# Value projections split amid the self scores, and the second key rotation amid the cross maxima, in a decoder layer

**Profile.** The page is one execution under the profiler, slowest core; times in us unless marked ns, Lnnn a source line. Parts: engine busy times, 40 slices in busy tenths (PEclk is TensorE's granted clock), DMA queues, the critical chain, the costliest instruction groups (busy, mean ns, idle before and its releaser), DMA issues.

```text
span 162.6 us, 3651 instructions; the slowest of 8 cores (158.2 to 162.6 us)
## 1 busy us (share of the span) xinstructions
PE 122.1 (75%) x1212; PEld 100.6 (62%) x1212; DVE 99.9 (61%) x203; ACT 69.5 (43%) x112; POOL 52.9 (33%) x62
## 2 busy tenths in 40 slices
PE   1999996979968943323852499758899999999940
PEld 1677764446766642323741386637799999999930
DVE  0419968914366888887997628765455573367552
ACT  1278696080728847730212962324712321524100
POOL 6136506061496742124690000011013340362311
PEclk9999997555999998555555559999999999999996
DMA  4994400693000157400000000000000000001001
GB/s 108 205 304 176 129 4 4 200 302 147 4 4 0 30 198 212 147 0 0 4 0 4 0 4 2 4 6 4 0 4 0 0 4 0 0 4 34 32 0 67
DMA packets 4449, 9.54 MB, mean 59 GB/s; under 512 B 1138, under 2 KB 2290, under 8 KB 4163
## 3 DMA queue, kind: packets, MB, share of 16 engines
q1 hardware_dynamic: 4208, 9.13, 18.4%
q10 hardware_dynamic: 191, 0.18, 0.6%
q0 software_dynamic: 32, 0.01, 0.0%
HBM read 8.18 MB, written 1.08 MB: 57 GB/s over the span
## 4 chain that ended last, share of the span: by engine, by line
PE 52%; DVE 19%; issue 13%; ACT 10%; DMA 1%; DVEq 1%; POOLq 0%; ACTq 0%; POOL 0%
DVE maxima L856 5%; PE max_scores L1115 5%; PE max_scores L1116 4%; PE max_scores L1117 4%; PE chain L1115 3%; PE chain L1132 3%; PE pv L1248 3%; PE chain L1117 3%; PE chain L1116 3%; ACT q_rows L618 3%; PE scores L1143 2%; PE max_scores L1199 2%; PE chain L1122 2%; DVE stream L897 2%; DVE stream L922 2%
## 5 line engine op out<-in xcount | busy, mean ns | idle before, releaser
L524 POOL TENSOR_TENSOR rstd<-rstd,minus_half 128x1 f32<-128x1 f32 x12 | 6.8, 564 | 56.1 <-DVE rstd L911 56.1
L856 DVE TENSOR_REDUCE maxima<-max_scores 128x8 f32<-128x512 f32 x23 | 15.1, 686 | 10.8 <-PE max_scores L1199 10.7
L648 ACT ACTIVATE probs<-scores 128x512 f32<-128x512 f32 x24 | 13.8, 594 | 14.0 <-PE scores L1229 13.5
L1248 PE MATMUL pv<-values,probs 128*64 128x64 f32 x384 | 16.9, 247 | 3.2 <-ACT probs L648 3.2
L1248 PEld LDWEIGHTS pv<-values,probs 128*64 128x64 f32 x384 | 15.5, 159 | 4.8 <-issue 4.5
L530 POOL TENSOR_TENSOR attn_w_then_hidden<-s_k,attn_w_then_hidden 128x512 fp32r<-128x512 f32 x7 | 9.0, 1292 | 15.3 <-ACT attn_w_then_hidden L689 15.3
L1199 PE MATMUL max_scores<-x_k,q 96*128 96x64 f16 x128 | 7.6, 221 | 6.1 <-DVE q L848 4.0
L1199 PEld LDWEIGHTS max_scores<-x_k,q 96*128 96x128 f16 x128 | 6.4, 117 | 7.8 <-issue 7.4
L689 ACT ACTIVATE attn_w_then_hidden<-s_k 128x512 fp32r<-128x512 f32 x8 | 5.1, 633 | 13.0 <-DVE s_k L944 13.0
L1229 PE MATMUL scores<-q,x_k 97*64 97x256 f16 x64 | 7.1, 322 | 3.1 <-DMA q<-maxima_t 2.8
L922 DVE TENSOR_SCALAR stream<-stream,mean_var,rstd 128x256 f32<-128x256 f32 x12 | 8.1, 684 | 1.9 <-POOL rstd L524 1.9
(11 more groups left out here) (185 smaller groups left out, 370.1 us busy)
## 6 DMA issues: line engine op xcount, KB each, us to landing
probs<-in_late_w SPq DMA_DIRECT2D x2, 512.0 KB, 7.2
q<-in_f_wg SPq DMA_DIRECT2D x1, 1024.0 KB, 8.1
q<-in_f_wu SPq DMA_DIRECT2D x1, 1024.0 KB, 10.7
probs<-in_f_wd SPq DMA_DIRECT2D x2, 512.0 KB, 5.2
x_k<-in_x_T SPq DMA_DIRECT2D x2, 256.0 KB, 5.5
stream<-in_x_tok SPq DMA_DIRECT2D x1, 512.0 KB, 10.0
cos_sin<-cos_sin_table SPq DMA_DIRECT2D x1, 512.0 KB, 4.2
k_split_parts<-k SPq DMA_DIRECT2D x4, 128.0 KB
```

Of the source, the lines that this page charges most:

```text
L648: nc.scalar.activation(PT[pr][:, bass.ts(x, 512)], psX[k % 2][:], ACT.Exp).then_inc(L.exp, 1)
L856: nc.vector.tensor_reduce(mx[t][:, bass.ts(m, 8)], max_banks(L, t)[m % len(max_banks(L, t))][:].rearrange("p (c k) -> p c k", k=SEQ), AX_X ...
L1248: last = nc.tensor.matmul(psO[pr][(h % 2) * SEQ:(h % 2 + 1) * SEQ, col:col + VW], PT[pr][:, bass.ts(h, SEQ)], vb(L, t)[:, pr, h * L.VS:h * ...
```

**Old kernel.**

- median of 3 runs: 163.11 us (163.09 to 164.81)
- profiled execution, its own time: 164.15 us
- its span, slowest core: 162.6 us (cores 158.2 to 162.6)
- busy: TensorE, VectorE, ScalarE, GpSimd: 122.1, 99.9, 69.5, 52.9 us
- mean granted TensorE clock of the slowest core: 0.844
- chain that ended last: PE 52%, DVE 19%, issue 13%, ACT 10%

**Task.**

```python
def attn(x):        # 16 heads of 16, E = 256, sequences of 64
    q, k, v = x @ Wq.T + bq, x @ Wk.T + bk, x @ Wv.T + bv
    scores = q @ k.T / 4, masked causally, + alibi
    return softmax(scores) @ v @ Wo.T + bo
def xattn(x, ctx):  # 32 heads of 8
    q = rope(x @ Wq); k, v = split(ctx @ Wkv); k = rope(k)
    return softmax(q @ k.T / sqrt(8)) @ v @ Wout + bout
def ffn(x):         # hidden 1024
    return (silu(x @ w_gate.T) * (x @ w_up.T)) @ w_down.T
x = layernorm(x + attn(x))
x = layernorm(x + xattn(x, ctx))
x = layernorm(x + ffn(x))
```

**Modification.** The projection of the raw values is split: half of tile 0's stays before the self maxima, the other half goes behind their transposition, and tile 1's goes behind the third score block. The rotations are renumbered as key 0, query 0, key 1, query 1; key 1 and query 1 are rotated amid and after the cross maxima of tile 0, and two of the four high row copies of the queries move from ScalarE to VectorE. The low halves of the up weights are split by GpSimd and no longer by VectorE. The down weights land in the buffer of the self keys when the self scores are done, and GpSimd splits them later. The cross projections move in TensorE's list, the cross scores and attention products are interleaved more finely with tile 1's maxima, and the last down products are ordered by half. Banks and waits follow.

```diff
-    s_raw = {"wq": cut(early[0], 0, EC, E), "wk": cut(early[0], 512, EC, E), "wv": cut(early[1], 0, EC, E)}
+    s_raw = {"wq": cut(early[0], 0, EC, E), "wk": cut(early[0], 512, EC, E), "wv": cut(early[1], 512, EC, E)}
...
-    wd_raw = [cut(late[i], 0, HID // P // 2, E) for i in range(2)]
+    wd_raw = [cut(K3[S][:, i], 0, HID // P // 2, E) for i in range(2)]
...
-        return (psJ, psM)[o][t]
+        return ((psJ[0], psM[0]), (psJ[1], psX[0]))[t][o]
...
-            if i == 0:
-                sw.wait(sp, "wo")
-                cw.wait(sp, "wk", "wv")
-            else:
-                cw.wait(sp, "wq", "wo")
+            sp.wait_ge(S.xscore, NT * S.STEPS)
...
-                                    cs[:, 0:1, bass.ts(u % NT, TOK)].to_broadcast([P, EC, TOK]),
+                                    cs[:, 0:1, bass.ts(u // 2, TOK)].to_broadcast([P, EC, TOK]),
...
         by_cos(0)
         inverse_deviation(S, 0, 0)
+        inverse_deviation(S, 0, 1)
         zero_values(C, 0)
-        inverse_deviation(S, 0, 1)
+        out_bias(C, 0)
         by_cos(1)
-        out_bias(C, 0)
         zero_values(C, 1)
-        by_cos(2)
         inverse_deviation(S, 1, 0)
         inverse_deviation(S, 1, 1)
-        pool.wait_ge(C.spread[1], len(C.spreads(1)))
+        pool.wait_ge(S.new, NT * NP)
+        fw.split_low(pool, nc.gpsimd, "wu", 0)
+        fw.split_low(pool, nc.gpsimd, "wu", 1)
+        by_cos(2)
+        out_bias(C, 1)
+        by_cos(3)
+        pool.wait_ge(C.spread[1], NT * len(C.spreads(1)))
         fw.split_low(pool, nc.gpsimd, "wd0")
         fw.split_low(pool, nc.gpsimd, "wd1")
-        out_bias(C, 1)
-        by_cos(3)
         inverse_deviation(C, 0, 0)
         inverse_deviation(C, 0, 1)
         inverse_deviation(C, 1, 0)
...
-            o, t = 1 - u // NT, u % NT
+            o, t = 1 - u % 2, u // 2
...
+            for i in range(QUADS // 2):
...
         high(1, 1, 1)
-        place_v_self(0)
         cw.split_high(act, "wk")
         cw.split_high(act, "wv")
         sw.split_high(act, "wo")
         third_copy(act, nc.scalar, S, 1, 1)
-        place_v_self(1)
+        place_v_self(0)
+        probs(S, 0, 0)
+        probs(S, 0, 1)
         cw.split_high(act, "wq")
         cw.split_high(act, "wo")
-        probs(S, 0, 0)
-        probs(S, 0, 1)
         probs(S, 0, 2)
+        place_v_self(1)
+        attn_high(S, 0, 0)
         probs(S, 0, 3)
         fw.split_high(act, "wg", 0)
-        attn_high(S, 0, 0)
         fw.split_high(act, "wg", 1)
         plain(0)
         attn_high(S, 0, 1)
-        plain(1)
-        fw.split_high(act, "wu", 0)
-        fw.split_high(act, "wu", 1)
         probs(S, 1, 0)
         probs(S, 1, 1)
+        probs(S, 1, 2)
         rot_high(0)
-        probs(S, 1, 2)
         probs(S, 1, 3)
         input_high(S, 0)
         place_v(0)
-        rot_high(1)
-        plain(2)
+        plain(1)
         attn_high(S, 1, 0)
         place_v(1)
-        fw.split_high(act, "wd0")
         attn_high(S, 1, 1)
-        rot_high(2)
+        rot_high(1)
         rows_high(0)
         spread_q(C, 0)
+        plain(2)
+        fw.split_high(act, "wu", 0)
+        fw.split_high(act, "wu", 1)
         input_high(S, 1)
+        rot_high(2)
+        fw.split_high(act, "wd0")
         fw.split_high(act, "wd1")
         plain(3)
+        probs(C, 0, 0)
+        probs(C, 0, 1)
+        probs(C, 0, 2)
         rot_high(3)
         rows_high(1)
-        probs(C, 0, 0)
-        probs(C, 0, 1)
-        spread_q(C, 1)
-        probs(C, 0, 2)
         probs(C, 0, 3)
         probs(C, 0, 4)
+        spread_q(C, 1)
         probs(C, 0, 5)
         probs(C, 0, 6)
+        attn_high(C, 0, 0)
         probs(C, 0, 7)
-        attn_high(C, 0, 0)
...
-        def rows_low(t):
+        def rows_dve(t):
 
             dve.wait_ge(C.lo[0], t + 1)
             wait_spread(dve, S, t)
             for i in range(QUADS):
                 nc.vector.tensor_copy(two_groups(rows(C, t, 0), 1, i),
                                       part16[0][t][quad(i), 1].rearrange("r c n -> r (c n)")).then_inc(C.rlo, 1)
+            for i in range(QUADS // 2, QUADS):
+                nc.vector.tensor_copy(two_groups(rows(C, t, 0), 0, i),
+                                      part16[0][t][quad(i), 0].rearrange("r c n -> r (c n)")).then_inc(C.rhi, 1)
 
         def spread_q(L, t):
...
-                dve.wait_ge(f_down, NP * JOBS * (t + 1) - (NP - 1 - pr if t == NT - 1 else 0))
+                dve.wait_ge(f_down, NP * JOBS * (t + 1) - (2 * (NP - 1 - pr) if t == NT - 1 else 0))
...
         spread_q(S, 1)
         maxima(S, 1, 0)
+        maxima(S, 1, 1)
         normalise(S, 0, 0)
-        maxima(S, 1, 1)
         attn_low(S, 0, 0)
-        normalise(S, 0, 1)
         maxima(S, 1, 2)
         maxima(S, 1, 3)
+        shifts(S, 1)
         add_residual(S, 0, 0)
-        shifts(S, 1)
+        normalise(S, 0, 1)
         statistics(S, 0, 0)
+        swapped(0)
         attn_low(S, 0, 1)
-        swapped(0)
         add_residual(S, 0, 1)
         statistics(S, 0, 1)
+        by_sin(0)
         normed(S, 0, 0)
-        by_sin(0)
         rotated(0)
         normed(S, 0, 1)
         rot_low(0)
-        swapped(1)
-        by_sin(1)
         input_low(S, 0)
-        rotated(1)
         normalise(S, 1, 0)
         normalise(S, 1, 1)
+        swapped(1)
+        attn_low(S, 1, 0)
+        by_sin(1)
+        add_residual(S, 1, 0)
+        rotated(1)
+        attn_low(S, 1, 1)
         rot_low(1)
-        attn_low(S, 1, 0)
-        swapped(2)
-        by_sin(2)
-        add_residual(S, 1, 0)
-        rotated(2)
+        rows_dve(0)
+        third_copy(dve, nc.vector, C, 0, 0)
         statistics(S, 1, 0)
-        attn_low(S, 1, 1)
-        rot_low(2)
-        rows_low(0)
-        third_copy(dve, nc.vector, C, 0, 0)
         spread_q(C, 0)
         add_residual(S, 1, 1)
         statistics(S, 1, 1)
@@ -1031,35 +1033,37 @@
         normed(S, 1, 1)
         maxima(C, 0, 1)
         input_low(S, 1)
-        fw.split_low(dve, nc.vector, "wu", 0)
         maxima(C, 0, 2)
         maxima(C, 0, 3)
-        fw.split_low(dve, nc.vector, "wu", 1)
+        swapped(2)
         maxima(C, 0, 4)
+        by_sin(2)
         maxima(C, 0, 5)
+        rotated(2)
+        rot_low(2)
         maxima(C, 0, 6)
         maxima(C, 0, 7)
+        shifts(C, 0)
         swapped(3)
-        shifts(C, 0)
         by_sin(3)
         rotated(3)
         rot_low(3)
-        rows_low(1)
+        rows_dve(1)
         third_copy(dve, nc.vector, C, 1, 0)
         spread_q(C, 1)
         maxima(C, 1, 0)
+        normalise(C, 0, 0)
         maxima(C, 1, 1)
         maxima(C, 1, 2)
         maxima(C, 1, 3)
+        attn_low(C, 0, 0)
         maxima(C, 1, 4)
         maxima(C, 1, 5)
+        add_residual(C, 0, 0)
         maxima(C, 1, 6)
         maxima(C, 1, 7)
-        normalise(C, 0, 0)
+        normalise(C, 0, 1)
         shifts(C, 1)
-        attn_low(C, 0, 0)
-        normalise(C, 0, 1)
-        add_residual(C, 0, 0)
         statistics(C, 0, 0)
...
-        def project_v_raw(t):
+        def project_v_raw(t, prs=range(NP)):
             pe.wait_ge(s_x[t], 16)
             pe.wait_ge(s_w["wv"], 16)
-            for pr in range(NP):
+            if t:
+                pe.wait_ge(S.exp, 2)
+            for pr in prs:
                 nc.tensor.matmul(value_bank[t][:, bass.ts(pr, E)], ones[0:1, 0:P], qkv_bias[0:1, 2], start=pr == 0, stop=False,
                                  skip_group_check=True)
                 for k in range(EC):
                     last = nc.tensor.matmul(value_bank[t][:, bass.ts(pr, E)], x_raw[t][:, k, bass.ts(pr, P)],
                                             s_raw["wv"][:, k], start=False, stop=k == EC - 1, skip_group_check=True)
-            last.then_inc(S.vproj, 1)
+            if NP - 1 in prs:
+                last.then_inc(S.vproj, 1)
 
         def project(t, o):
             cw.wait(pe, "wk" if o else "wq")
@@ -1151,7 +1158,10 @@
...
-                pe.wait_ge(S.mx, S.STEPS * NT)
+                if t:
+                    pe.wait_ge(S.exp, S.STEPS * NT)
+                else:
+                    pe.wait_ge(S.mx, S.STEPS * NT)
...
-            pe.wait_ge(C.plain, t + 1)
+            if t:
+                pe.wait_ge(S.mx, S.STEPS * NT)
+            else:
+                pe.wait_ge(C.plain, 1)
...
-            elif k == 1 and L is S and t == 0:
+                if L is C and t == 0:
+                    pe.wait_ge(C.plain, 3)
+            elif k == 3 and L is S and t == 0:
...
-        project_v_raw(0)
+        project_v_raw(0, [0])
         max_scores(S, 0, 0)
         max_scores(S, 0, 1)
         max_scores(S, 0, 2)
         max_scores(S, 0, 3)
         transpose_maxima(S, 0)
-        project_v_raw(1)
+        project_v_raw(0, [1])
         scores(S, 0, 0)
         scores(S, 0, 1)
         attend(S, 0, 0)
-        attend(S, 0, 1)
         max_scores(S, 1, 0)
         max_scores(S, 1, 1)
+        attend(S, 0, 1)
         scores(S, 0, 2)
```

(70 more changed lines are left out.)

**Forecast.** It took two in-order queues as the bound: TensorE around the raw value projections, then VectorE towards the cross maxima. 163.1 - 1.0 - 2.5 - 0.6 = 159.0 us, called 159.4 for unseen stalls; range 156.6 to 162.9.

**Effect.** Slower: a run takes 9.3% more time than it did.

The changed kernel takes 178.64 us (median of 4, 178.25 to 180.14) against 163.41 us for the kernel before on the same chip: a ratio of 1.093, interval 1.084 to 1.102. It is 15.2 us slower. In some executions one half of the chip shows a lower granted clock and the time is some per cent longer, whatever the kernel; ratios compare executions without that. The profiled execution took 180.14 us, with a span of 178.6 us on its slowest core (174.2 to 178.6 over the cores) and a mean granted TensorE clock of 0.802 there (0.844 before).

The account below looks back on a forecast made before the run.

Parts of the forecast that it names:

- Tile 0's second value half: Self part: moving this projection behind the first self maxima frees some 1.3 us, VectorE being busy until then anyway.
- The second raw value block: Self part: moved behind the third score block, most of its 6 us comes back; 1 us net gain counted.
- way to the other side: Self scores: block delays second tile's maxima and first attention output; 2 to 3 us lost, 164.5 us; over 1% slower 0.09.
- third rotation: Rotation said, in the slower case, to wait for GpSimd's two up-weight splits; within the 2 to 3 us lost there.
- The rotation ahead of the cross maxima: Before the first cross maximum product: two rotations instead of three, four instructions at 0.7 us, 2.8 us off VectorE.
- Tile 1's query: Cross part: its projection overlaps the shift row's transfer; part of 3 us less from cross start to second tile's scores.
- The GpSimd collision: Cross part: second LayerNorm scaling, 2.88 us for two instructions, held up by GpSimd's weight split, which now comes later.
- The maxima stage: Cross maxima: about even, as two weight splits leave VectorE (the first took 1.22 us) and second key rotation enters.
- The tail: End of kernel: the first of the two last residual additions can start 0.7 us sooner; 0.6 us gain counted.

**Why the prediction was wrong.**

The forecast was 159.4 us, a gain of 3.7 us. The kernel took 178.6 us. (A ratio below is a kernel's time divided by that of the kernel before.) The main cause is the order in which the engines' lists now meet: work was taken from places where it ran beside another engine's work and put where other engines wait for it. Two parts, each applied alone to the kernel before, cost 4.5% (171.36 us, the self part) and 3.5% (170.04 us, the rotation order with the restaging); together 8.0 of the measured 9.3%.

- **Tile 0's second value half ("frees some 1.3 us").** Ahead of the self maxima it freed nothing: TensorE waited 1.71 us for VectorE there instead, and its first self maxima product began at 22.37 us (22.46 before). On this core the granted clock from there to the maxima's transposition was then 0.65 (1.00 in the profile before), and the transposition came 0.9 us later (26.95 us, 26.01 before); on most other cores it came no later after that first product.

- **The second raw value block ("returns after the third score block; I count 1 us net", a gain).** This is the step that failed first: it saw that the block's 6 us at the low clock would stand somewhere, but not what had hidden them. Before, TensorE did it from 26.2 to 32.3 us (granted clock 0.52) while VectorE prepared tile 1 from 26.7 to 33.1 us, which TensorE needs for tile 1's maxima. With the block gone it waits for much of that time (0.76 and 1.70 us) and is only 3.1 us ahead at tile 1's first maxima product. Moved to 38.5 to 44.9 us (0.50), the block meets a VectorE with nothing to do, which idles 8.43 us. Behind it stand the copy of these values on ScalarE (1.24 us), which holds up the attention's high part there, then VectorE's low part and tile 1's last maxima. The fourth score block stands behind them all and starts 8.5 us later, the second residual addition of tile 0 starts 7.3 us later (57.17 us, 49.90 before), and the transposition for its query projection 8.8 us later. With this block alone put ahead again the changed kernel had a ratio of 1.070 instead of 1.093; with the whole self part put back, 1.077. So the block's place is worth some 2 points there; the fourth score block's place behind tile 1's maxima has a share too, which these runs do not separate. The forecast's way to the other side named this mechanism, and put 2 to 3 us on it together with a wait of the third rotation, where the self part alone measured 7.2 us (171.36 less 164.12). The third rotation did not wait long for the weight splits: they ended at 88.67 us, and VectorE came to its own product of that rotation at 88.87 us.

- **The rotation ahead of the cross maxima ("2.8 us off VectorE").** The four instructions did leave, but VectorE's time was not all that the stretch was made of. It is a serial chain: projection, plain copy on ScalarE, rotation on VectorE and GpSimd, high part on ScalarE, low part, row copies, third copy and spread on VectorE. From the end of tile 0's input low part to the first cross maxima product the changed kernel takes 16.1 us (65.28 to 81.38), before 13.35 us (57.74 to 71.09), though VectorE is busy for less of it (10.66 us, 11.07 before). The rotated query waits for ScalarE, which sits 3.06 us on the clearing of the value buffer: GpSimd now clears it behind the query's cosine product. Then come the two row copies (0.60 us) and the statistics of tile 1's first half, some 1.1 us between third copy and spread, which had stood in a gap earlier. Together the forecast had 3 us less from the start of the cross part to tile 1's scores; from the first cross maxima product to those scores it is 42.6 us, 37.4 before. Freed engine time on a chain of hand-offs is worth nothing unless it shortens a link.

- **Tile 1's query ("overlaps the shift row's transfer"; "3 us less").** The projection did overlap the transfer, and tile 0's cross scores come 0.9 us sooner after the first cross maxima product (16.9 us, 17.7 before); but it begins the same chain: from the plain copy at 98.45 us to the spread's end at 108.88 us it takes 10.4 us, and tile 1's maxima wait for it. Before, it was in place 5.9 us after the first cross scores; now 10.6 us after. ScalarE's list held a second lock on it, since the query's high part had moved behind three exponentials. With that one place restored the rotations alone went from 170.04 to 167.11 us, while projection and interleaving restored without it changed nothing in the changed kernel (178.78 us).

- **The clock (not in the sum).** In the stretch of tile 1's cross maxima the granted clock was 0.95 before and 0.71 after, 0.50 in the rotations alone, and 0.70 with ScalarE's place restored:

```profile
97.50:104.90 7.40, 6.07 (x128) 4.80 (x127) 5.98 (x10) 1.77 (x3) 0.00 (x0) 0.95 0.01 3
```

```profile
109.30:120.90 11.60, 8.96 (x126) 7.37 (x127) 7.44 (x14) 1.41 (x3) 4.43 (x2) 0.71 0.01 2
```

```profile
96.90:106.50 9.60, 9.07 (x127) 7.23 (x127) 5.94 (x10) 1.50 (x3) 4.49 (x2) 0.50 0.01 3
```

  These are the busy times by stretch of the kernel before, the changed kernel and the rotations alone: stretch, its length, busy time of TensorE, its weight loads, VectorE, ScalarE and GpSimd, each with its instructions, then the granted clock. The same products take 6.07 us of TensorE at 0.95 and 9.07 us at 0.50. In the changed kernel this stretch holds other products too (the first output projection), so not all of its 11.6 us is the clock's. Nor does the wait for ScalarE explain the whole loss of clock: without it the stretch had 0.70, not 0.95. The stretches at 0.71 and 0.50 begin behind a wait of TensorE for the spread query (2.70 us in the changed kernel, 3.18 us in the rotations alone); before the change TensorE was busy for 4.33 of the 4.5 us ahead. In the changed kernel the clock had risen ahead of the wait (1.00 from 104.8 to 109.3 us) and fell behind it. The Trainium skill's page "TensorE: Matmul & The Clock Gate", section "What's actually happening", says that the slow state is the default and that activity releases it; the traces agree as far as they go, since before the change, with TensorE busy, the clock rose at the start of this stretch, and in the changed kernel it fell behind the wait.

- **The GpSimd collision (the wait went as forecast, and part of its price came back elsewhere).** The two scalings that took 2.88 us beside a weight split on GpSimd take 0.73 us now. The splits of the up weights then run from 84.0 to 88.7 us, and VectorE's sine product beside GpSimd's work takes 1.58 us instead of 0.69. The maxima stage was about even, as forecast: 13.7 us from the first cross maxima product to their transposition, 14.6 before, with the query projection gone from it. The Trainium skill's page "GPSIMD Engine Reference", section "1. Specifications", says that the two engines share their way to on-chip memory for VectorE instructions with two inputs there; the traces agree: this product has two such inputs, and the maxima reductions, which read the accumulation banks, kept 0.69 us.

- **The tail (right).** The first of the last two residual additions comes 0.72 us sooner after VectorE's last hidden product (1.84 us, 2.56 us before); 0.6 us was forecast. The last scaling follows TensorE's last up product by 8.8 us, 9.6 before.

What stays open: 1.3 points of the 9.3, some 2 us, are not in the two parts that were run alone. Little of it lies in the self part, although tile 1's self scores and the transposition of tile 0's input are now 9.0 us apart and were 3.6: most of that is work moved from one side of these scores to the other, and from tile 0's fourth score block to the transposition it is 14.35 us, 14.07 before. The stretch from tile 1's first cross maxima product to the maxima's transposition is 11.66 us in the changed kernel and 9.53 us in the rotations alone (7.42 before). With the finer interleaving put back it is 9.53 us too, but that kernel took 178.73 us, no less than the changed one. So the cause of these 1.3 points is not shown. In the rotation part, 1.9 points remain after ScalarE's place is restored. There the way from the transposition of tile 0's input to the first cross maxima product takes 18.4 us, 16.7 before, and the stretch of tile 1's cross maxima 8.7 us, 7.4 before; the longer chain and the lower clock are the candidates, and their shares were not separated.

**What to carry to other kernels.**

Before moving work out of a place, look at what the other engines do during it: if they are busy with something that this engine must wait for next, the work was free there in part, and it can cost its full length where the others are idle. On a chain of hand-offs count the chain's own time from end to end, not an engine's busy time; and when a link moves, move it in the list of every engine that takes part, since the latest of them sets the start. Undoing one of several overlapping delays shows less than its cost: apply each part alone to the old kernel as well.

**What the runs showed of the hardware that was not expected.**

In one short stretch TensorE's busy time differed by 3 us with the granted clock: the 127 recorded products of tile 1's cross maxima took 9.07 us at a granted 0.50 and 128 took 6.07 us at 0.95, and the stretch 9.53 and 7.42 us. One ScalarE instruction group, moved in its list, made TensorE wait 3.18 us ahead of the stretch at 0.50; with the group back in its place the stretch had 0.70 and took 8.7 us. Two-input VectorE products slowed from 0.69 to 1.58 us beside GpSimd's work, while reductions out of the accumulation banks did not.
